# Masking a row's first token: one column instead of a whole tile, in the residuals of a twelve-layer transformer kernel

## The chip, the cores and the metric

One Trainium2 chip; the kernel is one program that runs on 8 of its cores, each core on its own stretch of tokens. The metric is the device time of the slowest core in microseconds (us). The engines are named as in the profile: PE (TensorE), DVE (VectorE), ACT (ScalarE), POOL (GpSimd) and SP (SyncE, which issues the DMAs here).

## The reference

The input is 2 rows of 1024 tokens of 128 numbers, all in float32. Three blocks follow one another: `x + 0.5 * f(layernorm(x))`, `x + window_attention(layernorm(x))`, and `x + 0.5 * f(layernorm(x))` once more with the same weights. The function f is a stack of six layers, and each layer is

```
def shift_tokens(t):
    a, s = jnp.split(t, 2, -1)
    s = jnp.pad(s, ((0, 0), (1, 0), (0, 0)))[:, :-1]
    return jnp.concatenate([a, s], -1)
...
for i in range(DEPTH):
    x = attn_layer(shift_tokens(x), Wqkv[i], ...) + x
    x = ffn_layer(shift_tokens(x), ln_g[i], ...) + x
```

The attention layer has 16 heads of 64, a window of 32 tokens, normalised and rotated queries and keys; the feed-forward layer is a layernorm, two matrices of 341 columns, a gelu gate and a matrix back. What matters for the change is `shift_tokens`: the upper 64 features of a token are those of the token before it, and for the first token of a row they are zero.

## The kernel before

**Placement.** Each core owns a run of tokens at the end of a window of 6 tiles of 128 tokens (`TILES`, `COLUMNS` = 768); what lies ahead of its run is computed again, since attention looks back, so early layers have more tiles (6, 5, 5, 5, 5, 4 in the first stack, 4, 3, 3, 3, 3, 3 in the second). All cores run one program, but a row's first token sits in another column of the window on each of the four cores of a row: in columns 386 and 172 on two of them, and ahead of the window on the others. `FIRST_TOKENS` holds 386 and 172. `EDGE_TILES` lists the tiles that these columns touch, and it is [1, 3].

**The residual stream.** It is kept transposed, features in the 128 partitions and tokens in the columns: `xT` between layers and `x1T` between the attention and the feed-forward half. The shift is done by writing: the lower 64 partitions of a result go to column c, the upper 64 to column c + 1. What then stands in the upper half of a row's first token is the token ahead of the row, and has to be made zero. `keep` is an input of 128 x 769 ones with a zero in the one column of this core's first token, and after each residual of an edge tile DVE multiplies the upper half by it.

**The stack.** `Plan` numbers the tiles of all six layers one after the other (30 in the first stack, two of which only give keys and values, and 19 in the second), and every engine runs the same loop `for i in plan.steps` over them. In step i, tile i has its queries, keys and values made, tile i-1 its scores and attention, and tile i-2 its output matrix and feed-forward. Each engine has its own order within the step, written out by hand, and the engines meet through semaphores. The parts that this text needs:

- DVE, in this order within a step: `attention_residual(i - 2)` (L931 and L932 add, L938 masks in edge tiles, then `x1_done`), `top_of(i - 1, 0)` (L898, the largest score of each head), `moments_of(i - 2)` (L950 statistics, L955 their combination), later `ffn_residual(i - 2)` (L986 and L987 add, L991 masks in edge tiles, then `x2_done`), then `norm_q` (L883).
- POOL, in this order: `scale_q`, `root`, `add_q` (L1035), `scale_k` and `scale_q` (two operations of L1053, back to back), `fold` (L1029), `ln_root(i - 3)` (L1078 and L1080, which wait for L955), `add_k` (L1041), `root` (twelve small operations), `add_k` (L1041), `add_q` (L1035), `scale_k` (L1053).
- PE: `ffn_tokens` (L675) waits for `x1_done`; the next layer's projections (L550) and whatever takes over the PSUM bank of `FO` (`times_v`, L642) wait for `x2_done`.

The mask waits for the addition ahead of it on the same engine (`edge_x1`, `edge_x2`). There are 10 edge tiles in the first stack and 6 in the second, so 16 masks at L938 and 16 at L991, and one more at L225, in the layernorm ahead of the second stack.

**Between the stacks.** `window_attention` clears two buffers at its start: DVE the first 32 columns of `kTall` (L1317, semaphore `k_zeroed`) and POOL all of `v_win` (L1372, semaphore `ones_done`). ACT waits for the first before it writes `kTall` (L1270) and for the second before it writes `v_win`.

Of the kernel before, what the change touches and what calls it, by code (L numbers as in the profile page):

```python
# [18 lines left out]
ALU = mybir.AluOpType  # L19
# [3 lines left out]
P = 128  # L23
# [45 lines left out]
STARTS = [end - COLUMNS for end in ENDS]  # L69
FIRST_TOKENS = [-s for s in STARTS if s < 0]  # L70

EDGE_TILES = sorted({(z - 1) // P for z in FIRST_TOKENS} | {z // P for z in FIRST_TOKENS} | {(z + WINDOW - 1) // P for z in FIRST_TOKENS})


def column(tile):
# [108 lines left out]
def layernorm_to_columns(nc, base, xT, ident, psum, name, first, scratch=None, sync=None, gpsimd=None, shifted=False, keep=None, scalar=None):  # L184


    with ExitStack() as ctx:  # L187
        sb = lambda n, s: ctx.enter_context(nc.sbuf_tensor(f"{name}_{n}", s, FP32))
        sem = lambda n: ctx.enter_context(nc.semaphore(f"{name}_{n}"))
        centred, square = scratch or (sb("centred", [P, TILES, DIM])[:], sb("square", [P, TILES, DIM])[:])  # L190
        GROUPS = [slice(t, min(t + 2, TILES)) for t in range(first, TILES, 2)]
        used = slice(first, TILES)
        mean, var = sb("mean", [P, TILES]), sb("var", [P, TILES])
        rstd, ta, tb = sb("rstd", [P, TILES]), sb("ta", [P, TILES]), sb("tb", [P, TILES])
        summed, mean_done, reduced, var_done = (sem(x) for x in ("summed", "mean_done", "reduced", "var_done"))
        newton, normed, turned, evacuated = (sem(x) for x in ("newton", "normed", "turned", "evacuated"))
        centred_done, squared = sem("centred_done"), sem("squared")
        block = ctx.enter_context(nc.Block())

        def full(g):  # L200
            return [P, g.stop - g.start, DIM]

        @block.vector
        def _(dve):
            dve.tensor_reduce(mean[:, used], base[:, used, :], AX_X, ALU.add).then_inc(summed, 1)
            dve.wait_ge(summed, 1)
            dve.tensor_scalar(mean[:, used], mean[:, used], -1.0 / DIM, None, ALU.mult).then_inc(mean_done, 1)
            dve.wait_ge(mean_done, 1)
            for g in GROUPS:
                dve.tensor_tensor(centred[:, g, :], base[:, g, :], spread(mean[:, g], full(g)), ALU.add).then_inc(centred_done, 1)  # L210
            for k, g in enumerate(GROUPS):
                dve.wait_ge(squared, k + 1)
                dve.tensor_reduce(var[:, g], square[:, g, :], AX_X, ALU.add).then_inc(reduced, 1)
            dve.wait_ge(reduced, len(GROUPS))
            dve.tensor_scalar(var[:, used], var[:, used], 1.0 / DIM, 1e-5, ALU.mult, ALU.add).then_inc(var_done, 1)
            dve.wait_ge(var_done, 1)
            Rsqrt(dve, newton, 0, var[:, used], rstd[:, used], ta[:, used], tb[:, used]).steps(LN_STEPS)
            dve.wait_ge(newton, LN_STEPS)
            for g in GROUPS:
                dve.tensor_tensor(centred[:, g, :], centred[:, g, :], spread(rstd[:, g], full(g)), ALU.mult).then_inc(normed, 1)  # L220
            for t in EDGE_TILES if keep is not None else []:
                if t >= first:
                    c = column(t) + 1
                    dve.wait_ge(evacuated, (t - first) // 2 + 1)
                    dve.tensor_tensor(xT[64:P, c:c + P], xT[64:P, c:c + P], keep[64:P, c - WINDOW:c - WINDOW + P], ALU.mult)  # L225

        @block.tensor
        def _(pe):
            for k, g in enumerate(GROUPS):
                pe.wait_ge(normed, k + 1)  # L230
                for n, t in enumerate(range(g.start, g.stop)):
                    last = nc.tensor.transpose(psum[:, k, n * P:(n + 1) * P], centred[:, t, :], ident[:])
                last.then_inc(turned, 1)

        @block.scalar
        def _(act):
            for k, g in enumerate(GROUPS):
                act.wait_ge(centred_done, k + 1)
                nc.scalar.activation(square[:, g, :], centred[:, g, :], ACT.Square).then_inc(squared, 1)
            if scalar:  # L240
                scalar(act)
            for k, g in enumerate(GROUPS):
                act.wait_ge(turned, k + 1)
                c, wide = column(g.start), (g.stop - g.start) * P
                if shifted:
                    nc.scalar.activation(xT[0:64, c:c + wide], psum[0:64, k, 0:wide], ACT.Copy)
                    nc.scalar.activation(xT[64:P, c + 1:c + 1 + wide], psum[64:P, k, 0:wide], ACT.Copy).then_inc(evacuated, 1)
                else:
                    nc.scalar.activation(xT[:, c:c + wide], psum[:, k, 0:wide], ACT.Copy).then_inc(evacuated, 1)

        if sync:
            block.sync(sync)
        if gpsimd:
            block.gpsimd(gpsimd)
# [25 lines left out]
class Plan:  # L280
# [76 lines left out]

    def group_at_edge(self, g):
        first, size = self.groups[g]
        return any(self.tile[first + k] in EDGE_TILES for k in range(size))  # L360

    def edges_before(self, g):
        return sum(self.group_at_edge(k) for k in range(g))
# [18 lines left out]
def stack(nc, dram, const, base, xT, psum, name, plan, kept, load_constants=None, constants_loaded=None, clear=None, clear_more=None):  # L382
# [3 lines left out]
    with ctx:  # L386
# [465 lines left out]
        def _(dve):  # L852
# [70 lines left out]
            def attention_residual(i):  # L923
                if not plan.closes(i):
                    return
                g = plan.closing[i]
                c, wide = plan.columns(g)
                dve.wait_ge(tenant_full, plan.number_of("WO", i) + 1)
                bank = bank_of("WO", i)
                moved = x1T[64:P, c + 1:c + 1 + wide]  # L930
                dve.tensor_tensor(x1T[0:64, c:c + wide], bank[0:64, 0:wide], xT[0:64, c:c + wide], ALU.add)  # L931
                last = dve.tensor_tensor(moved, bank[64:P, 0:wide], xT[64:P, c + 1:c + 1 + wide], ALU.add)  # L932
                if plan.group_at_edge(g):
                    last.then_inc(edge_x1, 1)
                    dve.wait_ge(edge_x1, plan.edges_before(g) + 1)
                    if constants_loaded and plan.group_layer(g) == 0:
                        constants_loaded(dve)
                    last = dve.tensor_tensor(moved, moved, keep[64:P, c + 1 - WINDOW:c + 1 - WINDOW + wide], ALU.mult)  # L938
                last.then_inc(x1_done, 1)

            def moments_of(i):
# [36 lines left out]
            def ffn_residual(i):  # L978
# [9 lines left out]
                if plan.group_at_edge(g):  # L988
                    last.then_inc(edge_x2, 1)
                    dve.wait_ge(edge_x2, plan.edges_before(g) + 1)  # L990
                    last = dve.tensor_tensor(moved, moved, keep[64:P, c + 1 - WINDOW:c + 1 - WINDOW + wide], ALU.mult)  # L991
                last.then_inc(x2_done, 1)

            for i in plan.steps:
# [104 lines left out]
def window_attention(nc, dram, const, base, xT, psum):  # L1099
# [8 lines left out]
    with ctx:  # L1108
# [16 lines left out]

        kv_full, kv_evac, q_spread = sem("kv_full"), sem("kv_evac"), sem("q_spread")
        s_full, max_done, exp_done = sem("s_full"), sem("max_done"), sem("exp_done")
        rec_done, lowered, ones_done = sem("rec_done"), sem("lowered"), sem("ones_done")
        p_turned, o_full, o_evac = sem("p_turned"), sem("o_full"), sem("o_evac")

        p_evac = [sem(f"p_evac_{bank}") for bank in range(2)]
        o_turned, oT_evac, y_full, y_added = sem("o_turned"), sem("oT_evac"), sem("y_full"), sem("y_added")
        k_zeroed = sem("k_zeroed")
        block = ctx.enter_context(nc.Block())

        S_BANKS, P_BANKS, O_BANK, OT_BANK, Y_BANK = [7, 0, 1], [2, 3], 4, 5, 6
# [124 lines left out]
        def _(act):  # L1261
            def evac_group(g):
                act.wait_ge(kv_full, g + 1)
                bank = psum[:, GROUP_BANKS[g], :]
                if g == 0:
                    i = nc.scalar.activation(qTall[:], bank[:, 0:COUNT * P], ACT.Copy, scale=1.0 / float(np.sqrt(HD)))
                elif g == 1:

                    act.wait_ge(k_zeroed, 1)
                    i = nc.scalar.activation(kTall[:, WINDOW:], bank[:, 0:COUNT * P], ACT.Copy)  # L1270
                else:
                    act.wait_ge(ones_done, 1)
                    into = v_win[:, 4 * (g - 2):4 * (g - 1), :].rearrange("p j (h x) -> p j h x", x=HX)[:, :, :, 0:HD]
                    i = nc.scalar.activation(into, bank[0:KEYS].rearrange("p (j h d) -> p j h d", j=4, h=HEADS), ACT.Copy)
                i.then_inc(kv_evac, 1)
# [38 lines left out]

        @block.vector
        def _(dve):
            dve.memset(kTall[:, 0:WINDOW], 0.0).then_inc(k_zeroed, 1)  # L1317

            def top_of(t, q):

# [48 lines left out]

        @block.gpsimd  # L1370
        def _(pool):
            pool.memset(v_win[:], 1.0).then_inc(ones_done, 1)  # L1372
            for t in range(1, COUNT):
                spread_q(pool, t)

# [185 lines left out]
```

## Time and profile before

| what | value |
|---|---|
| time, median of 3 runs | 1022.71 us (1022.51 to 1082.32) |
| the profiled execution | 1022.02 us |
| its span, from first to last instruction, slowest core (core 5) | 1020.2 us |
| spans of the 8 cores | 1015.9 to 1020.2 us |
| mean granted clock of TensorE, share of full | 0.971 to 0.977 |
| busy share on core 5 | PE 92%, POOL 76%, DVE 75%, ACT 66% |

The profiled execution has 1.8 us outside its span, and its own time lies 0.7 us under the median. The run of 1082.32 us is in a disturbed state of the chip and is compared with nothing. A row of the timeline gives start (us from the start of the span), duration (us), engine, line of the kernel, operation, what it writes and reads, the shapes, and in brackets the idle time of the engine just before it with what ended it.

### The profile page before, as it was taken

The numbers are of one execution on the slowest core, as the hardware profiler recorded it, in microseconds if no ns is written. First come the engines' busy times: TensorE is split into PE (matmuls) and PEld (weight loads), VectorE is DVE, ScalarE is ACT, GpSimd is POOL, SyncE is SP. The second block draws the span as 40 slices with busy tenths as digits, with TensorE's granted clock in tenths as the row PEclk, the third lists the DMA queues.
The fourth block names the chain that finished last, engine by engine and source line by source line (L and its number), as shares of the span: only waits on it lengthen the run. The fifth ranks groups of instructions, "written<-read, shape, count | busy, mean of one in ns | idle before, by whom it ended". The sixth has DMA issues, their size and how long they took to land. (4 is left out here: it accounts for less than half of the span.)

```text
span 1020.2 us, 29599 instructions; the slowest of 8 cores (1015.9 to 1020.2 us)
## 1 busy us (share of the span) xinstructions
PE 937.3 (92%) x10554; PEld 663.3 (65%) x10554; DVE 768.5 (75%) x1665; ACT 672.1 (66%) x1197; POOL 780.1 (76%) x1715
## 2 busy tenths in 40 slices
PE   3799999999999999799998688599999999999986
PEld 1367676776767766467776566267777776776764
DVE  4578878878888887678887465578887878888773
ACT  5466767767668676576766333366777867777663
POOL 4888888888888888788887040588888888888870
PEclk9899999999999999999999889799999999999997
DMA  7621252414423243131222000722333434443220
GB/s 192 186 64 46 63 131 64 98 52 131 106 56 119 65 107 110 43 106 44 66 64 65 2 1 7 236 66 60 86 110 94 129 100 132 106 116 104 61 65 9
DMA packets 59912, 88.28 MB, mean 87 GB/s; under 512 B 10876, under 2 KB 30584, under 8 KB 58232
## 3 DMA queue, kind: packets, MB, share of 16 engines
q1 hardware_dynamic: 59768, 86.39, 31.3%
q8 instruction: 87, 1.43, 0.6%
q14 instruction: 57, 0.47, 0.2%
HBM read 36.10 MB, written 0.20 MB: 36 GB/s over the span
## 5 line engine op out<-in xcount | busy, mean ns | idle before, releaser
L550 PE MATMUL psum<-f_w_qkv,xT 128*128 128x512 f32 x580 | 304.6, 624 | 7.1 <-PEq L187 3.4
L1053 POOL TENSOR_TENSOR f_qk<-f_straight,f_rnorm 128x512 f32<-128x512 f32 x192 | 197.7, 1050 | 0.2
L859 DVE TENSOR_TENSOR f_straight<-psum,f_turn_tables 128x512 f32<-128x512 f32 x192 | 131.2, 684 | 85.7 <-ACT f_squares L760 85.6
L785 ACT ACTIVATE kT<-psum 64x512 f32<-64x512 f32 x196 | 116.4, 594 | 82.2 <-PE psum L618 81.1
L805 ACT ACTIVATE f_oT<-psum 128x512 f32<-128x512 f32 x94 | 56.4, 602 | 144.8 <-PE psum L653 144.8
L861 DVE TENSOR_TENSOR f_crossed<-psum,f_turn_tables 128x512 f32<-128x512 f32 x192 | 130.5, 680 | 0.0
L1041 POOL TENSOR_TENSOR f_straight<-f_straight,f_crossed 128x512 f32<-128x512 f32 x98 | 124.7, 1272 | 5.2 <-DVE f_crossed L861 5.2
L550 PEld LDWEIGHTS psum<-f_w_qkv,xT 128*128 128x128 f32 x580 | 94.3, 196 | 51.9 <-issue 39.7
L1035 POOL TENSOR_TENSOR f_straight<-f_straight,f_crossed 128x512 f32<-128x512 f32 x94 | 119.8, 1274 | 0.0
L665 PEld LDWEIGHTS psum<-f_oT,f_w_o 128*128 128x128 f32 x752 | 90.8, 192 | 23.9 <-issue 21.8
L642 PE MATMUL psum<-v_win,f_pT 128*32 128x130 f32 x3008 | 102.7, 275 | 2.6 <-DVE xT L991 1.6
L571 PE MATMUL psum<-kT,f_qT 128*32 128x128 f32 x3008 | 102.2, 277 | 0.0
L571 PEld LDWEIGHTS psum<-kT,f_qT 128*32 128x32 f32 x3008 | 76.9, 110 | 27.7 <-issue 27.6
L665 PE MATMUL psum<-f_oT,f_w_o 128*128 128x128 f32 x752 | 91.9, 275 | 2.6 <-issue 2.6
L642 PEld LDWEIGHTS psum<-v_win,f_pT 128*32 128x32 f32 x3008 | 78.7, 108 | 21.8 <-issue 14.4
L898 DVE TENSOR_REDUCE f_neg_top<-psum 128x8 f32<-128x512 f32 x94 | 64.5, 686 | 29.8 <-PE psum L571 29.3
L920 DVE TENSOR_TENSOR f_o_tok<-psum,f_rtotal 128x384 f32<-128x384 f32 x141 | 72.4, 513 | 14.6 <-DVE f_rtotal L917 0.5
L699 PE MATMUL psum<-f_xnT,f_w 128*128 128x128 f32 (+1 forms) x564 | 77.6, 289 | 1.8 <-ACT f_xnT L816 1.8
L699 PEld LDWEIGHTS psum<-f_xnT,f_w 128*128 128x128 f32 (+1 forms) x564 | 66.8, 184 | 11.2 <-issue 11.2
L609 PEld LDWEIGHTS psum<-ident,f_qk 128*128 128x128 f32 x376 | 46.0, 143 | 39.8 <-issue 29.0
L760 ACT ACTIVATE f_squares<-psum 128x512 f32<-128x512 f32 x98 | 59.4, 606 | 17.1 <-PE psum L550 16.2
L618 PE MATMUL psum<-ident,f_qk 128*128 128x128 f32 x392 | 64.8, 289 | 5.1 <-POOL f_qk L1053 5.1
(138 smaller groups left out, 1852.3 us busy)
## 6 DMA issues: line engine op xcount, KB each, us to landing
v_win<-v_tok SPq DMA_DIRECT2D x282, 130.0 KB, 2.4
f_w_qkv<-in_Wqkv SPq DMA_DIRECT2D x12, 1024.0 KB, 7.6
v_win<-v_tok SPq DMA_DIRECT2D x188, 65.0 KB, 2.0
f_w_qkv<-in_Wqkv SPq DMA_DIRECT2D x12, 512.0 KB, 8.7
f_w_o<-in_Wo SPq DMA_DIRECT2D x12, 512.0 KB, 5.6
f_w<-in_W SPq DMA_DIRECT2D x12, 341.0 KB
f_qk_scales<-in_qk_scales SPq DMA_DIRECT2D x12, 128.0 KB, 3.1
f_w<-in_W SPq DMA_DIRECT2D x12, 128.0 KB
```

Of the source, the lines that this page charges most:

```text
L550: nc.tensor.matmul(psum[:, "qkv".index(what), :], xT[:, column(t):column(t) + P], w_qkv[:, l % 2, at:at + 512], start=True, stop=True).the ...
L571: last = nc.tensor.matmul(s_bank(g)[rows, at:at + P], qT[:, j, rows], keys, start=False, stop=True, skip_group_check=True, tile_position=( ...
L642: last = nc.tensor.matmul(bank[rows, at:at + 2 * VALUES], pT[:, j, rows], v_win[:, i % 2, b, :, j * VALUES:(j + 1) * VALUES], start=True, ...
L665: last = nc.tensor.matmul(bank[:, 0:size * P], w_o[:, l % 2, j, :], oT[:, j, 0:size * P], start=(j == 0), stop=(j == 7))
L699: last = nc.tensor.matmul(bank[0:m, part * 2 * P:part * 2 * P + wide], w_1[:, l % 2, at:at + m], xnT[:, 0:wide], start=True, stop=True, sk ...
L785: last = nc.scalar.activation(kT[r, 4 * half:4 * half + 4, h2, at:at + P], bank[r], ACT.Copy)
L859: dve.tensor_tensor(by_head(straight[:, c, :]), by_head(bank), cos.unsqueeze(1).broadcast_to([P, 8, DHEAD]), ALU.mult)
L861: return dve.tensor_tensor(halves(crossed[:, c, :]), halves(bank)[:, :, ::-1, :], sines, ALU.mult)
L920: dve.tensor_tensor(by_head(o_tok[:])[:, heads, :], bank[:, :, 0:DHEAD], spread(rtotal[:, heads], [P, 2 * (end - first), DHEAD]), ALU.mult ...
L1035: pool.tensor_tensor(straight[:, 2 * half, :], straight[:, 2 * half, :], crossed[:, 2 * half, :], ALU.add).then_inc(q_added, 1)
L1041: pool.tensor_tensor(straight[:, 2 * half + 1, :], straight[:, 2 * half + 1, :], crossed[:, 2 * half + 1, :], ALU.add).then_inc(k_added, 1)
L1053: return pool.tensor_tensor(by_head(qk[:, c, :]), by_head(straight[:, c, :]), spread(rnorm[:, at:at + 8], [P, 8, DHEAD]), ALU.mult)
```

## The change

The mask is multiplied into one column where it was multiplied into the 128 of an edge tile. `first_columns(tile)` gives the columns that can hold a first token in that tile, [204] for tile 1 and [418] for tile 3. The shape of `keep`, the additions and the wait between addition and mask stay. `EDGE_TILES` is written with one term less and is [1, 3] as before, so the score masks keep their size. In `window_attention` the two semaphores become one, `cleared_here`, for whose count of two ACT waits in both places.

```diff
-EDGE_TILES = sorted({(z - 1) // P for z in FIRST_TOKENS} | {z // P for z in FIRST_TOKENS} | {(z + WINDOW - 1) // P for z in FIRST_TOKENS})
+EDGE_TILES = sorted({z // P for z in FIRST_TOKENS} | {(z + WINDOW - 1) // P for z in FIRST_TOKENS})
+def first_columns(tile):
+    return [WINDOW + z for z in FIRST_TOKENS if (z - 1) // P == tile]
...
             for t in EDGE_TILES if keep is not None else []:
                 if t >= first:
-                    c = column(t) + 1
                     dve.wait_ge(evacuated, (t - first) // 2 + 1)
-                    dve.tensor_tensor(xT[64:P, c:c + P], xT[64:P, c:c + P], keep[64:P, c - WINDOW:c - WINDOW + P], ALU.mult)
+                    for c in first_columns(t):
+                        dve.tensor_tensor(xT[64:P, c:c + 1], xT[64:P, c:c + 1], keep[64:P, c - WINDOW:c - WINDOW + 1], ALU.mult)
...
     def group_at_edge(self, g):
         first, size = self.groups[g]
-        return any(self.tile[first + k] in EDGE_TILES for k in range(size))
+        return any(first_columns(self.tile[first + k]) for k in range(size))
+    def first_columns_of(self, g):
+        first, size = self.groups[g]
+        return [c for k in range(size) for c in first_columns(self.tile[first + k])]
...
-                    last = dve.tensor_tensor(moved, moved, keep[64:P, c + 1 - WINDOW:c + 1 - WINDOW + wide], ALU.mult)
+                    for at in plan.first_columns_of(g):
+                        last = dve.tensor_tensor(x1T[64:P, at:at + 1], x1T[64:P, at:at + 1], keep[64:P, at - WINDOW:at - WINDOW + 1], ALU.mult)
...
-                    last = dve.tensor_tensor(moved, moved, keep[64:P, c + 1 - WINDOW:c + 1 - WINDOW + wide], ALU.mult)
+                    for at in plan.first_columns_of(g):
+                        last = dve.tensor_tensor(xT[64:P, at:at + 1], xT[64:P, at:at + 1], keep[64:P, at - WINDOW:at - WINDOW + 1], ALU.mult)
...
-                    act.wait_ge(k_zeroed, 1)
+                    act.wait_ge(cleared_here, 2)
...
-                    act.wait_ge(ones_done, 1)
+                    act.wait_ge(cleared_here, 2)
...
-            dve.memset(kTall[:, 0:WINDOW], 0.0).then_inc(k_zeroed, 1)
+            dve.memset(kTall[:, 0:WINDOW], 0.0).then_inc(cleared_here, 1)
...
-            pool.memset(v_win[:], 1.0).then_inc(ones_done, 1)
+            pool.memset(v_win[:], 1.0).then_inc(cleared_here, 1)
```

## Rows read from the trace of the kernel before

**Rows 1.** The page's first part: busy us, share of the span, instructions.
```profile
PE 937.3 (92%) x10554; PEld 663.3 (65%) x10554; DVE 768.5 (75%) x1665; ACT 672.1 (66%) x1197; POOL 780.1 (76%) x1715
```

**Rows 2.** Groups of DVE instructions, shapes kept apart: busy us, mean ns | idle us before.
```profile
L938 DVE TENSOR_TENSOR x1T<-x1T,keep 64x128 f32<-64x128 f32 x16 | 17.2, 1073 | 0.5
L991 DVE TENSOR_TENSOR xT<-xT,keep 64x128 f32<-64x128 f32 x16 | 6.5, 404 | 0.6
...
L171 DVE TENSOR_TENSOR ln_tb<-ln_ta,ln_var 128x4 f32<-128x4 f32 x2 | 0.3, 164 | 0.1
L225 DVE TENSOR_TENSOR xT<-xT,keep 64x128 f32<-64x128 f32 x1 | 0.3, 291 | 1.2 <-ACT xT L247 1.2
```

**Rows 3.** Windows of four single steps: busy us (count) of PE, PEld, DVE, ACT, POOL.
```profile
137.29:155.33 18.04, 18.04 (x211) 13.04 (x210) 14.66 (x32) 13.35 (x25) 15.74 (x36) 1.00 0.62 155
155.33:173.96 18.63, 18.49 (x211) 13.02 (x210) 16.02 (x35) 13.49 (x25) 15.90 (x36) 1.00 0.22 59
283.35:302.94 19.59, 18.55 (x211) 13.00 (x210) 16.91 (x35) 13.50 (x25) 16.87 (x37) 1.00 0.22 56
697.12:715.36 18.24, 18.23 (x211) 12.98 (x210) 15.24 (x35) 13.38 (x25) 16.08 (x36) 1.00 0.23 61
```

**Rows 4.** Timeline of the mask-free step that begins at 137.29.
```profile
138.55 0.69 DVE L898 TENSOR_REDUCE f_neg_top<-psum 128x8 f32<-128x512 f32 x1 [0.66 <-PE psum L571]
...
139.82 0.22 POOL L1078 TENSOR_SCALAR f_lvare<-f_moments 128x1 f32<-128x1 f32 x1 [0.23 <-DVE f_moments L955]
...
147.29 0.34 DVE L986 SCALAR_TENSOR_TENSOR xT<-psum,f_ffn_cols,x1T 64x128 f32<-64x128 f32 x1 [0.60 <-PE psum L711]
...
148.03 2.03 POOL L1053 TENSOR_TENSOR f_qk<-f_straight,f_rnorm 128x512 f32<-128x512 f32 x2
```

**Rows 5.** Timeline of the masked step that begins at 155.33.
```profile
154.91 2.04 POOL L1053 TENSOR_TENSOR f_qk<-f_straight,f_rnorm 128x512 f32<-128x512 f32 x2
...
155.96 1.14 DVE L938 TENSOR_TENSOR x1T<-x1T,keep 64x128 f32<-64x128 f32 x1
...
158.33 0.22 POOL L1078 TENSOR_SCALAR f_lvare<-f_moments 128x1 f32<-128x1 f32 x1 [0.65 <-DVE f_moments L955]
...
165.72 0.34 DVE L986 SCALAR_TENSOR_TENSOR xT<-psum,f_ffn_cols,x1T 64x128 f32<-64x128 f32 x1 [0.52 <-PE psum L711]
...
166.47 0.29 DVE L991 TENSOR_TENSOR xT<-xT,keep 64x128 f32<-64x128 f32 x1
166.54 2.12 POOL L1053 TENSOR_TENSOR f_qk<-f_straight,f_rnorm 128x512 f32<-128x512 f32 x2
```

**Rows 6.** Timeline of the masked step that begins at 283.35.
```profile
286.35 0.22 POOL L1078 TENSOR_SCALAR f_lvare<-f_moments 128x1 f32<-128x1 f32 x1 [0.65 <-DVE f_moments L955]
...
294.54 2.10 POOL L1053 TENSOR_TENSOR f_qk<-f_straight,f_rnorm 128x512 f32<-128x512 f32 x2
294.56 1.18 DVE L991 TENSOR_TENSOR xT<-xT,keep 64x128 f32<-64x128 f32 x1
```

**Rows 7.** Timeline of the masked step that begins at 697.12.
```profile
696.79 2.14 POOL L1053 TENSOR_TENSOR f_qk<-f_straight,f_rnorm 128x512 f32<-128x512 f32 x2
...
697.74 0.29 DVE L938 TENSOR_TENSOR x1T<-x1T,keep 64x128 f32<-64x128 f32 x1
```

**Rows 8.** Timeline of core 0: two masked steps, and the L931 after each.
```profile
192.97 1.00 DVE L938 TENSOR_TENSOR x1T<-x1T,keep 64x128 f32<-64x128 f32 x1
...
210.84 0.28 DVE L931 TENSOR_TENSOR x1T<-psum,xT 64x128 f32<-64x128 f32 x1
...
247.55 1.17 DVE L938 TENSOR_TENSOR x1T<-x1T,keep 64x128 f32<-64x128 f32 x1
...
265.58 0.28 DVE L931 TENSOR_TENSOR x1T<-psum,xT 64x128 f32<-64x128 f32 x1
```

**Rows 9.** Timeline of the start of window_attention.
```profile
591.58 1.05 POOL L1372 MEMSET wa_v_win<- 96x1152 f32 x1 [15.66 <-POOLq L187]
...
595.41 0.60 ACT L1270 ACTIVATE wa_kTall<-psum 128x512 f32<-128x512 f32 x1 [1.11 <-PE psum L1178]
```

More of the change, by code:

```diff
@@ L1127, in window_attention @@
         s_full, max_done, exp_done = sem("s_full"), sem("max_done"), sem("exp_done")
-        rec_done, lowered, ones_done = sem("rec_done"), sem("lowered"), sem("ones_done")
+        rec_done, lowered = sem("rec_done"), sem("lowered")
         p_turned, o_full, o_evac = sem("p_turned"), sem("o_full"), sem("o_evac")
@@ L1132, in window_attention @@
         o_turned, oT_evac, y_full, y_added = sem("o_turned"), sem("oT_evac"), sem("y_full"), sem("y_added")
-        k_zeroed = sem("k_zeroed")
+        cleared_here = sem("cleared_here")
         block = ctx.enter_context(nc.Block())
```

## The prediction

> **What bounds the kernel now.** The page comes first: PE is busy for 92% of the span, POOL for 76%, DVE for 75% [rows 1]. The change only touches DVE, so the question is what hangs on DVE where the masks stand. The chain that ended last holds only the final microseconds here and says nothing of that. So I read the groups of DVE with their shapes kept apart: the same 64x128 multiplication takes 1073 ns on average at L938 and 404 ns at L991, while a lone one takes 291 [rows 2]. A mean like this hides two kinds, and only the timeline tells them apart.
>
> A step (from one L931 to the next) without a mask takes 18.04 us and one with two masks 18.63 [rows 3]. That makes the masks' price a matter of reading, not of guessing. In the mask-free step L898 waits for the scores of PE and starts 1.26 us in, and L1078 of POOL starts at 139.82, 2.53 in, after 0.23 of idle time [rows 4]. In the masked step L938 starts 0.63 in and takes 1.14, to 157.10, 1.77 in, so L898 behind it is 0.5 late, and L1078 starts 3.00 in, 0.47 late, after 0.65 idle [rows 5]. From L1078 on POOL's queue runs without a gap that the trace names: its L1053 starts 8.21 after L1078 in both [rows 4, 5], and what it gives goes by PE and ACT into the keys that the next step's scores need, whose top L898 takes. That is the loop that sets the step: POOL's chain from L1078 to L1053, closed through PE, ACT and L898. PE's busy time of 18.04 in an 18.04 us step is no floor, since it stretches with the step (18.49 of 18.63, 18.23 of 18.24) [rows 3].
>
> **Why L938 takes 1.14 instead of 0.29.** It starts at 155.96. The two operations of L1053 run from 154.91 to 156.95, so the second began near 155.93. L938 ends at 157.10, 0.15 after the second has ended [rows 5]. At 294.56 L991 starts 0.02 behind an L1053 and takes 1.18 [rows 6]. At 697.74 L938 starts while the first L1053 still has about 0.1 to go, gets in ahead of the second, takes 0.29, and the pair takes 2.14 instead of 2.04 [rows 7, 5]. So a DVE operation with two inputs in SBUF and POOL's L1053 exclude each other. Whoever comes second waits for the whole instruction, and the loser then does its own work. Of the 16 masks at L938 15 wait in this way, of those at L991 two; the means agree, since 14 x 0.291 and 2 x 1.2 make the 6.5 us of L991, and 15 x 1.13 and one of 0.29 the 17.2 us of L938 [rows 2].
>
> The Trainium skill states this: by "SBUF — State Buffer" (Who interferes with whom) a DVE instruction with two SBUF inputs contends with a GpSimd instruction that reads SBUF, the second one is blocked until the first is done, and issue order decides, not the shape. By that rule, and the trace agrees with 0.15 us after POOL's end, a mask of one column still waits. It speaks against a large gain from this change: by it the sum is the one below, and if a narrow operation slipped past, it would be the first rival's.
>
> **The change, part by part.**
>
> *Width of the mask.* A two-input operation of 128x4 takes 164 ns, one of 64x128 takes 291 [rows 2]. The trace has none of one column; between 0.14 (a bit under the 128x4) and 0.17 us, I take 0.16, which is nearest. So each mask gives up 0.13 us of its own work, waiting or not.
>
> *L938, in front of x1_done.* Its start doesn't move, so it still loses to the second L1053 and lasts 1.01 instead of 1.14. It ends 1.64 in, still behind the scores that come at 1.26, so L898, L955 and L1078 all come 0.13 sooner. The trace has this experiment: on core 0 one L938 took 1.00 instead of 1.17, and from its start to the next L931 it took 17.87 us instead of 18.03 [rows 8]. A shorter L938 shortens the step one for one. Gain 0.13 per step; bounds 0.10 and 0.17.
>
> *L991, in front of x2_done.* It starts 8.14 after L1078, and POOL's L1053 8.21 after it [rows 5]: DVE wins by 0.07, and POOL pays, its pair taking 2.12 instead of 2.03 [rows 4, 5]. That is on POOL's chain. With one column DVE holds what they share for next to nothing, so I take back 0.09; bounds 0 (if the hand-over costs, not the columns) and 0.12 (of the step's 0.59 beyond a mask-free one, what the 0.47 of L1078 leaves). What L991 gives DVE and PE itself, 0.13 earlier, has cover: DVE's next work, `norm_q`, is wanted by POOL only after the pair of L1053, and PE has its own work. If that cover were gone it would be worth up to 0.04 more a step, 0.5 us in all.
>
> *Sum.* 13 of the 16 masked steps of core 5 are of this kind: 13 x (0.13 + 0.09) = 2.9 us. In the two where L991 lost both masks give 0.13 each, as POOL isn't held up there: 0.5. In the one at 697.74 where nobody waited, two hold-ups of POOL go, 18.24 against 18.04 [rows 3]: 0.2. L225 ends its block, nothing covers it, 0.13 [rows 2]. Together 3.7 us.
>
> *The wait that is widened.* ACT's L1270 now waits for POOL's fill of `v_win` too, which ends at 592.63. L1270 starts at 595.41, behind PE [rows 9]: 2.8 us of cover, cost 0. Nothing but ACT's own queue stands behind it. The later waits were for that fill before. One semaphore less and the shorter list of tiles change no instruction of a step: 0.
>
> The profiled time of 1022.0 becomes 1018.3. The median of the runs shown is 0.7 above it, and I carry this over: **1019.0 us**, 0.36% less. Within this case the number of steps in which L991 loses moves the time in lumps: a lost one lasts 19.59 instead of 18.63, 0.96 more [rows 3, 6]. Core 5 has two, and the slowest of eight cores tends to be one with several; one or two either way give 1017 to 1021, and the bounds of the terms above 0.6 more or less.
>
> **Rivals.**
>
> *The narrow mask doesn't wait.* If an operation of one column gets by beside POOL's, L938 ends 0.8 in, L898 waits for PE as without a mask, and a masked step takes the mask-free 18.04. The gain is all that the masks cost: 13 x 0.59 = 7.7, with 2 x 1.55 for the two steps like that at 283.35 (19.59 against 18.04), 0.2 and 0.13, 11.1 us: 1011.6 us. For it: nothing in the trace shows a narrow one beside L1053. Against it: the wait is seen to be for the whole of the other's instruction, which doesn't ask how much the waiting one reads. 0.15.
>
> *The race at L991 is lost.* This is the one on the slow side. L991 wins by 0.07 us. In the mask-free step L986 comes 7.47 after L1078 and in the masked one 7.39 [rows 4, 5]; where the later pattern appears in a masked step, L991 starts 8.21 behind L1078 and loses [rows 6]. The change moves masked steps toward mask-free ones, and if it brought that pattern, each lost race would cost 0.96. The 3.7 us are gone with four further lost ones, and with all 14 the time is 1019.0 + 13.4 = 1032 us. Against it: both chains start at L1078, the width of L991 doesn't move its start, and L991 won behind the L938 of 1.00 us on core 0 (17.87 us to the next L931) and behind the one of 0.29 at 697.74 (a step of 18.24) [rows 3, 8], which lie on either side of the new 1.01 and of no mask. 0.07. A slowdown of over 2% would need 20 us, more than all races lost.
>
> *Nothing comes of it.* The hand-over, not the columns, costs both at L938 and at L991, or the time won at L1078 is waited out elsewhere, or the masks were never narrowed where they count: 1021 to 1023, 1022.5. Against it is the pair on core 0 [rows 8]. 0.08.
>
> **How the numbers follow.** The forecast has 0.70, the rivals 0.15, 0.07 and 0.08. The forecast and its nearest neighbour leave out more than 2 in 10, so the range takes in the first rival: 1010.5 to 1022. The forecast's own range is 1016.5 to 1021.5. Every case but a wholly lost race by chance with something else stays within 2% (about what a measurement of this kernel can tell from no change): 0.01 faster, 0.98, 0.01 slower.
>
> **What would show it.** In the profile after, L938 should stand at about 1.01 us in nearly all of its 16 places and L991 at 0.16, masked steps at 18.4, mask-free ones at 18.04, L1078 2.87 into a masked step, and POOL's pair behind L991 at 2.03. L938 at 0.16 everywhere with steps of 18.04 is the first rival; L991 near 1.05 in many steps, and these 0.96 longer, is the second. The forecast is wrong if the one-column mask is no longer held by POOL, or if the small shift turns the 0.07 us race.

## The result, and the profile after

The changed kernel takes 1019.6 us (median of 9 runs) against 1022.5 us before (9 runs): ratio 0.9975, 95% interval 0.9963 to 0.9986. By the ratio that is 2.6 us less (2.9 between the two medians), where 3.7 were forecast. The profiled execution took 1019.47 us, with a span of 1017.7. In part of the executions behind this study some cores had a lower granted clock; they are left out of every comparison (which leaves two executions each of `wide_at_x2` and `one_input_both_again` and none of `one_input_both`, whose ratio on record, 1.0098, is therefore not used), and the "mean span" of a kernel is that over all its cores at a granted clock of 0.965 or more.

From here on lines are numbered as in the changed kernel: L938 is now L948, L991 is L1002, L898 is L907, L1078 is L1089, L986 is L996, L931 is L940 and L1053 is L1064.

First the spans of the slowest and the fastest of the eight cores, and the groups of DVE with their shapes kept apart (busy us, mean ns).

```profile
core 3: 1017.7 us, clock 0.971
...
core 7: 1012.2 us, clock 0.977
```

```profile
L948 DVE TENSOR_TENSOR x1T<-x1T,keep 64x1 f32<-64x1 f32 x16 | 14.3, 895 | 0.6
L1002 DVE TENSOR_TENSOR xT<-xT,keep 64x1 f32<-64x1 f32 x16 | 6.0, 374 | 0.6
L230 DVE TENSOR_TENSOR xT<-xT,keep 64x1 f32<-64x1 f32 x1 | 0.2, 157 | 1.2 <-ACT xT L252 1.2
```

A lone mask now takes 157 ns where it took 291 [rows 2]. The mean at L948 is still 895 ns, where it was 1073: 128 times fewer columns, and little less time. The mean of the eight spans fell from 1018.1 to 1014.6 us, by 3.5; the slowest fell only from 1020.2 to 1017.7, by 2.5, and it is another core.

The windows of three steps of core 3 answer to [rows 3]: mask-free, typical masked, and one in which L948 did not wait. Columns: window, length, then busy us (count) of PE, PEld, DVE, ACT and POOL.

```profile
136.84:154.88 18.04, 18.03 (x211) 13.04 (x210) 14.66 (x32) 13.36 (x25) 15.73 (x36) 1.00 0.63 156
154.88:173.23 18.35, 18.35 (x211) 13.03 (x210) 15.74 (x34) 13.49 (x25) 15.71 (x36) 1.00 0.23 60
460.51:479.50 18.99, 18.26 (x211) 12.95 (x210) 15.86 (x35) 13.39 (x25) 16.81 (x37) 1.00 0.22 58
```

The timeline of the typical masked step, which answers to [rows 5]:

```profile
154.44 2.05 POOL L1064 TENSOR_TENSOR f_qk<-f_straight,f_rnorm 128x512 f32<-128x512 f32 x2
154.88 0.28 DVE L940 TENSOR_TENSOR x1T<-psum,xT 64x128 f32<-64x128 f32 x1
155.51 1.00 DVE L948 TENSOR_TENSOR x1T<-x1T,keep 64x1 f32<-64x1 f32 x1
...
157.74 0.22 POOL L1089 TENSOR_SCALAR f_lvare<-f_moments 128x1 f32<-128x1 f32 x1 [0.56 <-DVE f_moments L965]
...
165.87 0.16 DVE L1002 TENSOR_TENSOR xT<-xT,keep 64x1 f32<-64x1 f32 x1
165.95 2.04 POOL L1064 TENSOR_TENSOR f_qk<-f_straight,f_rnorm 128x512 f32<-128x512 f32 x2
```

A mask of one column starts at 155.51 and ends at 156.51, 0.02 us after POOL's pair (154.44 + 2.05 = 156.49): it took a whole microsecond, 0.84 of it waiting, for 0.16 us of work. L1089 starts 2.86 into the step instead of 3.00, and POOL's pair behind L1002 takes 2.04 instead of 2.12 [rows 5]. The step is 18.35 us long instead of 18.63.

And the timeline of a masked step in which L948 did not wait:

```profile
460.19 2.05 POOL L1064 TENSOR_TENSOR f_qk<-f_straight,f_rnorm 128x512 f32<-128x512 f32 x2
460.51 0.28 DVE L940 TENSOR_TENSOR x1T<-psum,xT 64x128 f32<-64x128 f32 x1
461.13 0.16 DVE L948 TENSOR_TENSOR x1T<-x1T,keep 64x1 f32<-64x1 f32 x1
...
463.04 0.22 POOL L1089 TENSOR_SCALAR f_lvare<-f_moments 128x1 f32<-128x1 f32 x1
...
470.50 0.34 DVE L996 SCALAR_TENSOR_TENSOR xT<-psum,f_ffn_cols,x1T 64x128 f32<-64x128 f32 x1 [0.60 <-PE psum L720]
...
471.23 2.04 POOL L1064 TENSOR_TENSOR f_qk<-f_straight,f_rnorm 128x512 f32<-128x512 f32 x2
471.25 1.04 DVE L1002 TENSOR_TENSOR xT<-xT,keep 64x1 f32<-64x1 f32 x1
```

Here L948 gets in between the two operations of POOL and takes 0.16. L1089 comes 2.53 in, as in a mask-free step, and then L1002 starts 0.02 after POOL's L1064 and waits it out: the step takes 18.99 us, where such a step took 18.24 before [rows 3]. Before, 11 of the 128 masks at L938 (8 cores, 16 each) took 0.29 us, and behind all 11 L991 won its race. After, 6 of the 128 at L948 took 0.16, and behind all 6 L1002 lost. In all, 13 masks at L991 were held up before and 18 at L1002 after; core 3, the slowest, has 4 of them. A part of this is chance, since `semaphores_only`, whose masks are those of before, had 15.

### The profile page after: what moved, and what is told of

It reads as the page before. It is cut to its first block and busy times, and to the rows that moved or that the text cites. A ratio compares the mean times of both kernels' runs of the same rounds, so it can differ in the third digit from the quotient of the medians.

```text
span 1017.7 us, 29599 instructions; the slowest of 8 cores (1012.2 to 1017.7 us)
## 1 busy us (share of the span) xinstructions
PE 935.9 (92%) x10554; PEld 663.0 (65%) x10554; DVE 765.6 (75%) x1665; ACT 672.0 (66%) x1197; POOL 778.0 (76%) x1715
## 5 line engine op out<-in xcount | busy, mean ns | idle before, releaser
L1064 POOL TENSOR_TENSOR f_qk<-f_straight,f_rnorm 128x512 f32<-128x512 f32 x192 | 196.3, 1043 | 0.2
L794 ACT ACTIVATE kT<-psum 64x512 f32<-64x512 f32 x196 | 116.2, 593 | 82.2 <-PE psum L627 81.0
L814 ACT ACTIVATE f_oT<-psum 128x512 f32<-128x512 f32 x94 | 56.3, 600 | 145.0 <-PE psum L662 144.9
L907 DVE TENSOR_REDUCE f_neg_top<-psum 128x8 f32<-128x512 f32 x94 | 64.6, 687 | 29.6 <-PE psum L580 29.2
L708 PEld LDWEIGHTS psum<-f_xnT,f_w 128*128 128x128 f32 (+1 forms) x564 | 66.8, 184 | 11.1 <-issue 11.1
L892 DVE TENSOR_REDUCE f_norm<-f_squares 128x8 f32<-128x512 f32 x94 | 64.0, 681 | 6.6 <-ACT f_squares L762 5.2
```

What stands on the lines that cost most here:

```text
L708: last = nc.tensor.matmul(bank[0:m, part * 2 * P:part * 2 * P + wide], w_1[:, l % 2, at:at + m], xnT[:, 0:wide], start=True, stop=True, sk ...
L794: last = nc.scalar.activation(kT[r, 4 * half:4 * half + 4, h2, at:at + P], bank[r], ACT.Copy)
L1064: return pool.tensor_tensor(by_head(qk[:, c, :]), by_head(straight[:, c, :]), spread(rnorm[:, at:at + 8], [P, 8, DHEAD]), ALU.mult)
```

## The experiments

The theory to be tested has three parts. A DVE operation with two inputs in SBUF and POOL's multiplications exclude each other for the whole instruction. A masked step is as long as L1089 is late plus what L1002 takes from POOL. And the race at L1002 hangs on L1089's lateness, that is, on the wait at L948. All edits below are to the changed kernel except the last, and all times are against the kernel before on the same chip.

### One mask wide again

```diff
-                    for at in plan.first_columns_of(g):
-                        last = dve.tensor_tensor(x1T[64:P, at:at + 1], x1T[64:P, at:at + 1], keep[64:P, at - WINDOW:at - WINDOW + 1], ALU.mult)
+                    last = dve.tensor_tensor(moved, moved, keep[64:P, c + 1 - WINDOW:c + 1 - WINDOW + wide], ALU.mult)
```

> The mask after the attention residual is 128 columns wide again, the one after the feed-forward residual stays one column. My theory (a two-input DVE operation and POOL's L1053 exclude each other, and a step is L1078's lateness plus a fixed tail that POOL's hold-up by the second mask lengthens): first mask 1.14 us, L1078 3.00 into a masked step, tail 15.50, so typical masked steps of 18.50 us, between 18.63 and 18.37; time about 1020.9 us, ratio 0.998. Rival (the second mask's width costs POOL nothing, all the gain came from the first): steps of 18.63 us and the time of before, ratio 1.000.

The same edit at the other residual:

> The mask after the feed-forward residual is 128 columns wide again, the one after the attention residual stays one column. My theory: first mask 1.01 us, L1078 2.87 into a masked step, second mask 0.29 with POOL's pair of multiplications behind it at 2.12 instead of 2.03, tail 15.63, steps of 18.50 us; about 1020.9 us, ratio 0.998. Rival (the second mask's width costs nothing): steps of 18.37 and the time of the changed kernel, ratio 0.9975.

Timeline of a typical masked step, first with the wide mask at the attention residual (core 1), then with the wide one at the feed-forward residual (core 5):

```profile
155.03 0.28 DVE L940 TENSOR_TENSOR x1T<-psum,xT 64x128 f32<-64x128 f32 x1
155.66 1.16 DVE L947 TENSOR_TENSOR x1T<-x1T,keep 64x128 f32<-64x128 f32 x1
158.06 0.22 POOL L1088 TENSOR_SCALAR f_lvare<-f_moments 128x1 f32<-128x1 f32 x1 [0.65 <-DVE f_moments L964]
166.19 0.16 DVE L1001 TENSOR_TENSOR xT<-xT,keep 64x1 f32<-64x1 f32 x1
166.26 2.05 POOL L1063 TENSOR_TENSOR f_qk<-f_straight,f_rnorm 128x512 f32<-128x512 f32 x2
...
173.55 0.28 DVE L940 TENSOR_TENSOR x1T<-psum,xT 64x128 f32<-64x128 f32 x1
```

```profile
155.09 0.28 DVE L940 TENSOR_TENSOR x1T<-psum,xT 64x128 f32<-64x128 f32 x1
155.72 1.02 DVE L948 TENSOR_TENSOR x1T<-x1T,keep 64x1 f32<-64x1 f32 x1
157.97 0.22 POOL L1088 TENSOR_SCALAR f_lvare<-f_moments 128x1 f32<-128x1 f32 x1 [0.57 <-DVE f_moments L965]
166.10 0.29 DVE L1001 TENSOR_TENSOR xT<-xT,keep 64x128 f32<-64x128 f32 x1
166.17 2.12 POOL L1063 TENSOR_TENSOR f_qk<-f_straight,f_rnorm 128x512 f32<-128x512 f32 x2
...
173.59 0.28 DVE L940 TENSOR_TENSOR x1T<-psum,xT 64x128 f32<-64x128 f32 x1
```

Both steps are 18.50 to 18.52 us long, half way between 18.63 and 18.37, but for different reasons: L1088 is 3.03 in with a tail of 15.49 behind it in the one, and 2.88 in with a tail of 15.62 in the other. So each narrow mask gives 0.13 us per typical step, and they add up. The rivals, by which the second one's width costs nothing, fall. These two kernels don't tell whether the second mask's width acts through POOL, as the theory has it, or through DVE's own queue; that is settled below.

The totals part. With the first mask wide and the second narrow the ratio was 0.9992 (0.9977 to 1.0008), and the mean span 1016.1 us against 1018.1: 2.0 less, as expected; the ratio alone, whose interval takes in 1, would not exclude the rival. With the first narrow and the second wide no ratio came out (1021.3 and 1022.3 us are the times); the mean span was 1017.4 us, only 0.7 less than before where 1.9 were expected. The trace says why: 26 of its 128 second masks were held up, twice as many as before, among them those behind a first mask of 0.16 us on core 5.

### Another form of mask, at both residuals

```diff
-                        last = dve.tensor_tensor(x1T[64:P, at:at + 1], x1T[64:P, at:at + 1], keep[64:P, at - WINDOW:at - WINDOW + 1], ALU.mult)
+                        last = dve.tensor_scalar(x1T[64:P, at:at + 1], x1T[64:P, at:at + 1], keep[64:P, at - WINDOW:at - WINDOW + 1], None, ALU.mult)
```

and the same for `xT`. The product is the same; the kept value is now a scalar of each partition and no second tensor.

> Both masks stay one column wide but are tensor_scalar operations: one tensor in SBUF, the kept value as a pointer scalar. My theory (the second SBUF input is what collides with POOL): both masks take 0.16 us wherever they stand, L1078 comes 2.53 into every step, POOL's pair is never held up, masked steps take the mask-free 18.04 us, 11 us less than before: 1011.5 us, ratio 0.989. Rival (every DVE operation that only touches SBUF waits for POOL, however many inputs): the first mask still takes 1.01 us, masked steps 18.37 us, ratio 0.9975.

The mean span was 1008.9 us against 1018.1, and for a ratio it ran again:

> The kernel with both one-column masks as tensor_scalar operations once more, for a time of undisturbed runs: its first profile had masked steps of 18.17 us, mask-free ones of 18.03, and no mask longer than 0.22 us. My theory: 9 us less than before, about 1013 us, ratio 0.991, and the spans of its eight cores close together, since no race is left to be lost. Rival (the gain was of that one chip or profile): ratio above 0.995.

Ratio 0.9913 (0.9895 to 0.9930), from times of 1012.1 and 1013.5 us. Its masks take 214 and 213 ns on average, where 0.16 us was expected. A masked step of its slowest core:

```profile
153.41 2.05 POOL L1064 TENSOR_TENSOR f_qk<-f_straight,f_rnorm 128x512 f32<-128x512 f32 x2
153.84 0.28 DVE L940 TENSOR_TENSOR x1T<-psum,xT 64x128 f32<-64x128 f32 x1
154.47 0.21 DVE L948 TENSOR_SCALAR x1T<-x1T,keep 64x1 f32<-64x1 f32 x1
155.10 0.69 DVE L907 TENSOR_REDUCE f_neg_top<-psum 128x8 f32<-128x512 f32 x1 [0.42 <-PE psum L580]
156.37 0.22 POOL L1089 TENSOR_SCALAR f_lvare<-f_moments 128x1 f32<-128x1 f32 x1 [0.22 <-DVE f_moments L965]
...
164.57 2.03 POOL L1064 TENSOR_TENSOR f_qk<-f_straight,f_rnorm 128x512 f32<-128x512 f32 x2
164.59 0.21 DVE L1002 TENSOR_SCALAR xT<-xT,keep 64x1 f32<-64x1 f32 x1
...
172.01 0.28 DVE L940 TENSOR_TENSOR x1T<-psum,xT 64x128 f32<-64x128 f32 x1
```

The first mask starts just after the second operation of POOL's pair has begun and takes 0.21; the second starts 0.02 behind POOL's L1064, exactly where the two-input one loses, and takes 0.21 as well. L907 waits for PE again, L1089 comes 2.53 in, and the step takes 18.17 us (18.04 was expected). None of the 256 masks on the eight cores was held up, though 244 of them started while an L1064 was running. So it is the second SBUF input that collides, neither the fact that only SBUF is touched nor the place. That the kind of instruction isn't it can be read off L940 in the same fence: a TENSOR_TENSOR too, but with one of its inputs in PSUM, it takes 0.28 while POOL's pair runs.

This is the best kernel of the study, 9 us or 0.9% under the one before.

### No masks

Leaves both residual masks out, so what stands in the upper half of a row's first token is not made zero there.

```diff
                 if plan.group_at_edge(g):
-                    last.then_inc(edge_x1, 1)
-                    dve.wait_ge(edge_x1, plan.edges_before(g) + 1)
                     if constants_loaded and plan.group_layer(g) == 0:
                         constants_loaded(dve)
-                    for at in plan.first_columns_of(g):
...
```

> Leaves both residual masks out, with their waits on the additions, so the upper half of a row's first token is not made zero in the residuals. The floor of what masks can cost. My theory: steps of 18.04 us everywhere, 1011 us, ratio 0.989, within 1 us of the kernel with one-input masks. Rival (masked steps are long for another reason than the masks, such as the other work of an edge tile): steps of the edge tiles stay above 18.3 us and the ratio above 0.994.

Ratio 0.9915 (0.9892 to 0.9937), mean span 1009.1 us; the step that was masked lasts 18.04 (L940 at 154.10 and 172.14). The whole kernel is therefore 9 us under the one before, and the one-input kernel equals it within what can be told, though its masked steps are 0.13 longer, 2 us in 16. The starts of L940 tell where the 11 us of the prediction went. On the mean core the 16 steps that have masks took 299.1 us before, 290.8 with one-input masks and 288.5 without masks, so 10.7 us did come out of them here. But the other steps took 538.0 us in this profile against 537.1 before and 536.8 with one-input masks, and there are a few tenths more at either end. What makes them longer isn't known; the total of no masks is no clean floor, and that it equals the one-input kernel's is in part chance.

### The first mask alone in the other form, then the second alone

> Only the mask after the attention residual becomes the one-input form; the one after the feed-forward residual stays the one-column two-input multiplication. My theory (the wait of the first mask delays L1078 and so POOL's pair, and this delay is what lets the second mask win its race): without the first wait L1078 comes 2.53 into every masked step, the second mask starts 0.02 us behind POOL's first L1053 everywhere and takes 1.05 us, masked steps take 19.0 us instead of 18.37, so about 12 us more than with both in one-input form: 1024 us, ratio 1.002 or above, slower than the changed kernel although one of its waits is gone. Rival (the race is decided by something else, and a shorter first mask is simply a gain): second mask 0.16 us nearly everywhere, steps of 18.04, 1013 us.

> Only the mask after the feed-forward residual becomes the one-input form; the first stays the one-column two-input multiplication. My theory: first mask 1.01 us as in the changed kernel, L1078 2.87 in, second mask 0.21 in all 16 places, no step of 19 us left, masked steps of 18.4 us: about 2.5 us less than the changed kernel, 1017 us, ratio 0.994. Rival (the lost races cost nothing on the slowest core): the changed kernel's time, ratio 0.9975.

With the first alone the ratio is 1.0045 (1.0033 to 1.0057), slower than the kernel before: a median of 1026.3 us against 1021.8. Group of the second mask and timeline of its slowest core:

```profile
L1002 DVE TENSOR_TENSOR xT<-xT,keep 64x1 f32<-64x1 f32 x16 | 16.5, 1029 | 0.6
```

```profile
156.11 0.28 DVE L940 TENSOR_TENSOR x1T<-psum,xT 64x128 f32<-64x128 f32 x1
156.74 0.21 DVE L948 TENSOR_SCALAR x1T<-x1T,keep 64x1 f32<-64x1 f32 x1
158.63 0.22 POOL L1089 TENSOR_SCALAR f_lvare<-f_moments 128x1 f32<-128x1 f32 x1 [0.23 <-DVE f_moments L965]
166.10 0.34 DVE L996 SCALAR_TENSOR_TENSOR xT<-psum,f_ffn_cols,x1T 64x128 f32<-64x128 f32 x1 [0.60 <-PE psum L720]
166.83 2.03 POOL L1064 TENSOR_TENSOR f_qk<-f_straight,f_rnorm 128x512 f32<-128x512 f32 x2
166.85 1.04 DVE L1002 TENSOR_TENSOR xT<-xT,keep 64x1 f32<-64x1 f32 x1
```

The next L940 is at 175.09, so the step is 18.98 us long. Of the 128 second masks 126 were held up. Taking a wait of 0.8 us off DVE has made the kernel 7 us slower than the changed one. The rival, by which a shorter first mask is simply a gain, is refuted.

With the second alone the ratio is 0.9947 (0.9934 to 0.9960), median 1016.6 us. Not one of the 128 second masks was held up, the masked steps take 18.42, and where the first didn't wait 18.16. That is 3 us better than the changed kernel (ratio 0.9947 against 0.9975). With the four of them the two masks are told apart:

| first mask | second mask | second ones held up, of 128 | typical masked step, us | ratio to before |
|---|---|---|---|---|
| two inputs, one column | two inputs, one column | 18 | 18.37 | 0.9975 |
| one input | two inputs, one column | 126 | 18.98 | 1.0045 |
| two inputs, one column | one input | 0 | 18.42 | 0.9947 |
| one input | one input | 0 | 18.17 | 0.9913 |

### The semaphores alone

To the kernel before only the merge of the two semaphores of `window_attention` was made.

```diff
-                    act.wait_ge(k_zeroed, 1)
+                    act.wait_ge(cleared_here, 2)
...
-                    act.wait_ge(ones_done, 1)
+                    act.wait_ge(cleared_here, 2)
```

> The kernel before with only the one part of the change that touches window_attention: both clears count on one semaphore, and ACT waits for two. My theory: POOL's clear ends 2.8 us ahead of L1270, so nothing moves: ratio 1.000. Rival (the widened wait costs): L1270 later than 3.8 us after the clear's start, ratio above 1.001.

Ratio 1.0004 (0.9995 to 1.0012). Timeline:

```profile
590.24 1.05 POOL L1372 MEMSET wa_v_win<- 96x1152 f32 x1 [16.53 <-POOLq L187]
...
594.07 0.60 ACT L1270 ACTIVATE wa_kTall<-psum 128x512 f32<-128x512 f32 x1 [1.11 <-PE psum L1178]
```

The fill ends at 591.29, 2.8 us ahead of L1270, which is as late behind it as before [rows 9]. The widened wait costs nothing.

## Why the prediction was right, and where it was not

**The bound.** Right in its first half, wrong in its second. L1078 (now L1089) sets the step: moving it by 0.13 moved the step by 0.13, both in the changed kernel, where it is half of the gain, and with the second mask alone made wide. But the way from there to the next step isn't POOL's chain to L1053, as the prediction had it; it goes by L996 and the second mask through DVE and PE, which the term of the second mask shows.

**The narrow mask still waits.** Right, and the main point. 1.01 us was forecast, and typical is 1.00 to 1.02 on core 5. What stands in the Trainium skill, "SBUF — State Buffer" (Who interferes with whom), that two SBUF inputs make a DVE instruction contend and that issue order and not shape decides, holds in every one of these runs. The one-input kernels agree with its other half, that a DVE instruction with at most one SBUF input, outside the modes in which it uses both ports for one tensor, does not contend: 0 of 256 masks were held up, all of them one column wide.

**Its own work.** Right: 0.16 us was taken, 0.157 measured.

**What the second mask takes from POOL.** This step failed, in its path and so in its size. I took 0.09 us from the pair of L1053, with 0.12 as the upper bound, and held that the 0.13 which L991 gives DVE and PE has cover. The tail from L1078 to the next step went from 15.62 to 15.49 us, so the term is 0.13, which is just what the mask lost in its own time (0.291 less 0.157), while POOL's pair got back only 0.08 (2.12 to 2.04). There is no cover: PE waits for the second mask itself, and then for what stands behind it in DVE's queue. The first three lines are from the step at 154.88 after, the last from the one at 283.35 before, in which L991 lost.

```profile
166.28 1.07 PEld L651 LDWEIGHTS psum<-v_win,f_pT 128*32 128x32 f32 x40 [0.23 <-DVE xT L1002]
168.51 0.42 PEld L662 LDWEIGHTS psum<-ident,f_o_tok 128*128 128x128 f32 x4 [0.66 <-DVE f_o_tok L929]
169.21 0.60 ACT L814 ACTIVATE f_oT<-psum 128x512 f32<-128x512 f32 x1 [3.04 <-PE psum L662]
...
295.79 1.31 PE L642 MATMUL psum<-v_win,f_pT 128*32 128x130 f32 x40 [0.78 <-DVE xT L991]
```

Behind L814 ACT works without a gap down to the keys (L794) that the next scores need. The traces of all kernels agree: from L996 to the next L940 a typical step takes 8.11 us with a second mask of 0.16, 8.17 with the one-input one of 0.21, 8.25 with the wide one of 0.29, 9.00 with a held-up one of 1.04 and 9.13 with one of 1.18. That is 7.95 or 7.96 us plus the mask's own duration each time, with POOL's pair at 2.12 as well as at 2.03. The rows of before had it too: a lost race made the step 0.96 us longer [rows 3, 6] though POOL was held up no more than in the typical step.

So a typical masked step gained 0.26 to 0.27 us and not 0.22. From core 5 before to core 5 after, the 16 masked steps gave 3.9 us together.

**The step in which nobody waited.** Wrong, and it took back what the typical steps gave beyond the forecast. The prediction gave such a step a gain of 0.2 us, and it held against the lost race that L991 had won behind a first mask of 0.29 as well as behind one of 1.00. The measured step is 18.99 instead of 18.24, 0.75 more. What I overlooked is that even the mask of 0.29 held up POOL, and L1078 with it: it started 2.58 in, not 2.53 (699.70 less 697.12 in the trace of before). Apart from single steps, L996 starts in all these runs at the later of two moments, 9.99 into the step or 7.38 to 7.39 after L1089; L1002 follows 0.75 later, and POOL's L1064 starts about 8.20 after L1089. With L1089 at 2.58 DVE is there at 10.74 and POOL at 10.78; with L1089 at 2.53 POOL is there at 10.73, just ahead of DVE. The mask-free step had shown both numbers, 7.47 (with 0.75 added, 8.22) and 8.21, in the very rows that I cited [rows 4], and I named the rival but held that the evidence spoke against it. It decides only where the first mask doesn't delay L1089. A step of core 6 in `semaphores_only`, whose masks are as wide as before, bears this out:

```profile
859.48 0.28 DVE L931 TENSOR_TENSOR x1T<-psum,xT 64x128 f32<-64x128 f32 x1
860.11 0.45 DVE L938 TENSOR_TENSOR x1T<-x1T,keep 64x128 f32<-64x128 f32 x1
862.00 0.22 POOL L1078 TENSOR_SCALAR f_lvare<-f_moments 128x1 f32<-128x1 f32 x1 [0.85 <-DVE f_moments L955]
870.22 1.18 DVE L991 TENSOR_TENSOR xT<-xT,keep 64x128 f32<-64x128 f32 x1
```

Here the first mask, which ends 0.15 after POOL's pair (858.36 + 2.05 = 860.41), waited for a moment only, and so neither held up POOL nor came late for the scores: L1078 is 2.53 in, and the wide L991 loses too.

**From a core to the slowest core.** The sum was made for one core, and that it came out for the mean core, 3.5 us against 3.7, is partly luck. On the mean core the 16 masked steps gave 3.2 us (299.1 to 295.9) where 3.6 were forecast, the larger gain of the typical ones being eaten by the 18 held-up masks in place of 13, each worth 0.6 to 1.0 us (18.99 and 19.33 against 18.37). Another 0.6 us came between the two stacks, from the last L940 of the first to the first L940 of the second, and of these the mask of L225 explains 0.13. That stretch lasts between 104.1 and 106.7 us in every kernel of the study, now on this core and now on that. Cores 3 and 7 after both have that last L940 at 568.60, and the next one is at:

```profile
674.68 0.28 DVE L940 TENSOR_TENSOR x1T<-psum,xT 64x128 f32<-64x128 f32 x1
672.68 0.28 DVE L940 TENSOR_TENSOR x1T<-psum,xT 64x128 f32<-64x128 f32 x1
```

Core 3 after is 3.1 us over the mean of the spans; 1.0 of them are in its masked steps, with 4 held-up masks, and 1.4 between the stacks. Core 5 before was 2.1 over the mean, with 0.3 in its masked steps and 1.5 in its mask-free ones, while core 6 with 4 held-up masks was shorter. So the premise that the slowest core tends to be one with several lost races isn't borne out by these two profiles. Over the executions, the slowest core lies 3.0 us over the mean after (8 of them), 2.1 before (17), and 1.65 to 1.94 in the kernels in which none or nearly all of the second masks are held up (2 to 5 each). Most of the distance is there without the races, then, and that some cores lose more of them than others would add the 1 us by which the mean core gained more than the slowest; how many each core lost is known only for the profiled execution, so this last part is an inference. I had put a lost race or two into the range, not into the forecast. What makes the stretch between the stacks differ wasn't tried.

**The rivals.** That a narrow mask doesn't wait was wrong for the instruction that the change uses. Its worth was set at 11.1 us; the masked steps of the kernel without masks gave 10.7 and those of the one-input kernel 8.3, and both whole kernels gave 9. That the race is lost everywhere didn't happen here, but the mechanism is real: it is what the kernel with only the first mask in one-input form shows, 126 of 128 times. That nothing comes of it is excluded by the interval.

**What stays open.** Why L996 can't start before 9.99 into a step wasn't tried. PE counts as busy all through a mask-free step (18.03 of 18.04 us), which would make its own queue the reason, but it counts as busy all through the masked step at 154.88 too, where its weight loads wait for DVE. So this stays open. Nor was it tried what makes L996 come 0.05 to 0.15 later in single masked steps, as at 293.81 before, which accounts for the other held-up masks.

## What to carry to other kernels

Where a small DVE instruction shows two durations in one group, look at what POOL runs at its start before making it narrower: if both its inputs are in SBUF, its width is not its price, and a form with one tensor input (here one column, with a per-partition scalar) may be worth several times the narrowing (here 0.9% against 0.25%). Before taking a wait away, follow who arrives late because of it, since a wait at one place can be what wins a race of a few hundredths of a microsecond at another. Ask of an operation not only which engine it holds up but what waits for it and stands behind it on its own engine, for here that was the whole price of the second mask. And with eight cores, make the sum for the mean core and look separately at what makes one core the slowest; here a good part of that lay outside the steps that the change touches.

## What the runs showed of the hardware

- A two-input DVE operation of one column that waits for a POOL operation ends about 0.02 us after it; one of 128 columns ends 0.15 after it. A multiplication of POOL that starts just behind a DVE mask of 128 columns takes 1.12 us instead of 1.04, and behind one of one column 1.04 to 1.05.
- A one-column `tensor_scalar` with a per-partition scalar takes 213 ns, a one-column two-input multiplication 157. The form without contention is the slower one by itself, and it leaves a masked step at 18.17 us instead of 18.04.
- If DVE starts its operation while the first of two POOL operations that stand back to back is about to end, it gets in between them (0.16 us at 461.13); 0.02 us after one has started it waits for that one to its end (1.04 us at 471.25).
- PE can count as busy in a whole step (18.35 of 18.35 us at 154.88) in which its weight loads wait 0.23 and 0.66 us for DVE.
